# Thirty of the 1875 hop groups of a graph kernel, fetched row by row by SyncE instead of gathered by GpSimd

## The chip, the cores and the metric

One core of one Trainium2 chip. The metric is the device time of one execution in microseconds (us), given as the median of several runs of the same program.

## The reference

A graph of 12500 nodes with 64 features and 400000 edges, sorted by destination. After a layer norm and a relu, three hops run:

```python
for _ in range(K_HOPS):                       # 3
    msg = h[src] * edge_weight[:, None]
    h = jax.ops.segment_sum(msg, dst, num_segments=N_NODES)
```

The result is added to x. A second layer norm and one graph convolution follow: for every edge z = [h[dst], h[src], edge_attr], message sigmoid(z @ Wf + bf) * softplus(z @ Ws + bs), summed by destination, added to h, a last matmul with relu, added to x. The change touches the three hops alone.

## The kernel before

The 400000 edges are 3125 tiles of 128 edges (TILES). Five tiles are a **group** (GROUP), 625 groups are a hop, and five groups are a round (the body of the loops, BODY = 25 tiles). One hop goes over the 625 groups in order; four engines work on each group:

- **POOL** (GpSimd), gather_group, L416: waits until the group's indices are in idx (idx_ready) and until its place in the ring of 25 tiles is free (slot_free, L419), then issues five indirect DMAs, one a tile, each of which gathers 128 rows of 256 bytes from h_table in HBM into gathered[:, tile, 0:64] (L413). In the hops the second half of each tile's 128 columns is not used.
- **ACT**, scale_group, L515: waits for each tile's landing and scales it by the edge weights into msg (L526, which frees the tile's place), after a small copy (L522); then it copies the next indices for this place (L528).
- **PE**, sum_group, L689: one matmul a tile of msg with pick, a 128 x 128 matrix of zeros and ones that sums the edges of a tile by destination rank (L696).
- **DVE**, hop_step, L955: loads the group's five base ranks into registers (L931), makes the picks of the group two places ahead (L926), and adds the five sums of this group to acc at the loaded ranks (L944).

msg and the sums in PSUM have three slots (SLOTS), taken as 0, 1, 2, 0, 1 within a round; pick has five. DVE hands the semaphore sums_added, ACT slot_free, PE sums_ready; all of them count tiles in the order of the hop, with CREDIT = 25 to start from.

After the last addition of a hop, 14 batches turn the sums by rank back into rows of nodes (stage_batch, L425 on POOL and L530 on ACT, turn and spread on PE), and **SP** (SyncE) stores each batch of the new h to h_table (L345 to L349), for which POOL waits before the next hop. In the hops SP does nothing else. In hop 0, POOL gathers ten groups (EARLY = 2 rounds, L443) before two small gathers on which the first ranks depend; SP stores and loads these first ranks (L338, L341) before it enters its hop loop. In the last phase, the convolution, POOL gathers all 3125 tiles again from src_table, and SP loads for each group edge attributes, five windows of 128 rows at an address from registers (load_group, L368: a register load of five values at L369, then L374 and five times L376) and a row block (L363).

Of the kernel before, what the change touches and what calls it, by code (L numbers as in the profile page):

```python
# [18 lines left out]
P = 128  # L19
# [11 lines left out]
HOPS = 3  # L31
# [7 lines left out]
BY_BANK = 4  # L39
EPS = 1e-5  # L40


def build(nc, x, src_t, dst_t, dst_rows, w_t, attr_t, w_f, w_s, b_f, b_s, w_m, b_m, out):
# [5 lines left out]
    GROUPS = TILES // GROUP  # L49
    NT = -(-NODES // P)  # L50
# [22 lines left out]
    with ctx:  # L73
# [103 lines left out]
        first_rank_regs = acc[ROW:ROW + 1, 8 * GROUPS:8 * GROUPS + 8 * NBATCH].bitcast(I32)  # L177
        dst_at = scratch[0:NT, 0:P].bitcast(I32)
# [37 lines left out]
        gather_done = [sem(f"gather_done_{j}") for j in range(BODY)]  # L216
        slot_free = sem("slot_free")
# [86 lines left out]
        def _(sp):  # L304
# [6 lines left out]
            sp.dma_start(src[:, TILES:TILES + BODY], src_t[:, 0:BODY]).then_inc(src_loaded, 16)  # L311
# [32 lines left out]

            with sp.Fori(0, HOPS) as hop:  # L345
                with sp.Fori(0, NBATCH) as b:
# [60 lines left out]
        def _(pool):  # L407
# [35 lines left out]
            for i in range(EARLY):  # L443
                for q in range(GROUPS_IN_BODY):
                    gather_group(0, i, q, h_table, FEAT)
# [18 lines left out]
            with pool.Fori(0, ROUNDS) as i:  # L464
                for q in range(GROUPS_IN_BODY):
                    gather_group(HOPS, i, q, src_table, F2)
# [12 lines left out]
        def _(act):  # L479
# [35 lines left out]
            def scale_group(phase, i, q):  # L515

                r = phase * ROUNDS + i
                g = r * GROUPS_IN_BODY + q
                t = i * BODY + q * GROUP

                act.wait_ge(sums_ready, g * GROUP + (CREDIT - GROUP))
                nc.scalar.copy(msg[:, q % SLOTS, :, FEAT], first_dst[:, bass.ds(t, GROUP)])  # L522
# [5 lines left out]
                nc.scalar.copy(idx[:, q * GROUP:(q + 1) * GROUP], src[:, bass.ds(t + BODY, GROUP)]).then_inc(idx_ready, 1)  # L528
# [21 lines left out]
            with act.Fori(0, HOPS) as hop:  # L550
                with act.Fori(0, ROUNDS) as i:
                    for q in range(GROUPS_IN_BODY):
                        scale_group(hop, i, q)
# [100 lines left out]
        def _(pe):  # L654
# [59 lines left out]
            with pe.Fori(0, HOPS) as hop:  # L714
                with pe.Fori(0, ROUNDS) as i:
                    for q in range(GROUPS_IN_BODY):
                        sum_group(hop, i, q)
# [113 lines left out]
        def _(dve):  # L831
# [140 lines left out]
            def rest_of_hop(hop, first_round):  # L972
                with dve.Fori(first_round, ROUNDS - 1) as i:
                    for q in range(GROUPS_IN_BODY):
                        hop_step(hop, i, q)
                for q in range(GROUPS_IN_BODY):
                    hop_step(hop, ROUNDS - 1, q)
# [4 lines left out]
            with dve.Fori(0, EARLY) as i:  # L982
                for q in range(GROUPS_IN_BODY):
                    hop_step(0, i, q)
# [60 lines left out]
            def edge_sum(i, o):  # L1045
# [3 lines left out]
                for j in range(GROUP):  # L1049
                    dve.wait_ge(gather_done[q * GROUP + j],  # L1050
                                i * (16 * CONV_BODY // GROUPS_IN_BODY) + 16 * (o // GROUPS_IN_BODY + HOPS * ROUNDS + 1))
# [108 lines left out]
```

## Time and profile before

| | us |
|---|---|
| median of three runs | 16289.21 |
| lowest and highest of them | 16282.4, 16319.17 |
| the profiled execution, its own time | 16317.0 |
| its span, from first to last instruction | 16315.2 |
| busy time of POOL, PE, DVE, ACT in it | 11986.4, 9598.9, 7347.0, 5555.9 |
| TensorE's granted clock over the span (share of full speed) | 0.592 |

The span falls into a set-up of some 70 us, three hops of some 4000 us each with about 70 us between their gathers for the turn, a stretch of some 200 us that prepares the convolution, and the convolution, about 4000 us. An engine's busy time counts its instructions alone: the time in which POOL's sequencer prepares the next gather is not in it, and appears as idle time with the word "issue".

### The profile page before, as it was taken

To read this page: it belongs to the slowest core of one execution; us is meant where nothing else is said; L and a number is where in the kernel's file an instruction comes from. 1 tells how busy PE (TensorE), PEld (TensorE's weight loads), DVE (VectorE), ACT (ScalarE), POOL (GpSimd) and SP (SyncE) were. 2 spreads that over 40 slices of the span, in tenths; PEclk is the share of its full clock that TensorE was granted. 3 is DMA by queue.
4 is the path that set the end of the run, shared out by engine and by line. 5 is a ranking of instruction groups with operands and counts; after the bars stand their busy time and mean duration, and the time that the engine had idled before them with its cause. 6 is when DMAs were issued, how large, how long until landed. Compare 5 with 4: busy or idle time off the path is not lost.

```text
span 16315.2 us, 246361 instructions
## 1 busy us (share of the span) xinstructions
PE 9598.9 (59%) x42864; PEld 5533.0 (34%) x42864; DVE 7347.0 (45%) x18757; ACT 5555.9 (34%) x16754; POOL 11986.4 (73%) x12749
## 2 busy tenths in 40 slices
PE   4555555555555555555555555555566767677777
PEld 2222222223222222222322222222246656566666
DVE  4333333333333333333333333333347777777776
ACT  2333333333333333333333333333334444444443
POOL 6777777776777777777677777777747777777775
PEclk5555555555555555555555555555558888888887
DMA  2111111111111111111111111111126666666664
GB/s 58 26 26 26 26 26 26 26 26 30 26 26 26 26 26 26 26 26 26 29 26 26 26 26 26 26 26 26 26 59 173 170 169 170 170 168 170 168 171 119
DMA packets 1068333, 1021.33 MB, mean 63 GB/s; under 512 B 338285, under 2 KB 847373, under 8 KB 1067387
## 3 DMA queue, kind: packets, MB, share of 16 engines
q0 software_dynamic: 400064, 512.85, 15.3%
q1 hardware_dynamic: 667518, 501.20, 11.0%
q10 hardware_dynamic: 416, 4.43, 0.1%
q14 instruction: 322, 2.64, 0.1%
q8 instruction: 13, 0.21, 0.0%
HBM read 983.79 MB, written 33.60 MB: 62 GB/s over the span
## 4 chain that ended last, share of the span: by engine, by line
POOL 63%; issue 25%; DVE 5%; PE 2%; DMA 2%; DVEq 2%; POOLq 1%; ACT 0%; ACTq 0%; SPq 0%
POOL gathered L413 62%; DVE acc L944 1%; DVE psum L1052 1%; DMA gathered<-src_table,idx 1%; PE psum L711 1%; DVEq L931 1%; DVE scratch L1061 1%; DVE scratch L1074 1%; POOLq L434 0%; POOLq L419 0%; POOLq L418 0%; DVEq L944 0%; PE psum L824 0%; POOLq L420 0%; PE psum L782 0%
## 5 line engine op out<-in xcount | busy, mean ns | idle before, releaser
L413 POOL DMA_INDIRECT gathered<-h_table,idx x9375 | 8911.4, 951 | 2957.6 <-issue 2890.6
L696 PE MATMUL psum<-pick,msg 128*65 128x128 f32 x18750 | 6405.2, 445 | 5388.2 <-ACT msg L526 5192.4
L944 DVE TENSOR_TENSOR acc<-acc,psum 65x128 f32 (+1 forms) x12500 | 3532.9, 283 | 6592.2 <-PE psum L696 5263.2
L526 ACT ACTIVATE msg<-gathered,w 128x64 f32<-128x64 f32 x9375 | 3264.5, 348 | 8040.9 <-DMA gathered<-h_table,idx 8040.6
L696 PEld LDWEIGHTS psum<-pick,msg 128*65 128x65 f32 x18750 | 2760.5, 208 | 9032.4 <-issue 7192.2
L413 POOL DMA_INDIRECT gathered<-src_table,idx x3125 | 2997.3, 959 | 1124.4 <-issue 1011.1
L926 DVE TENSOR_TENSOR pick<-psum,rel 128x640 f32<-128x640 f32 x2500 | 2055.2, 822 | 1278.1 <-issue 1275.9
L780 PE MATMUL psum<-w,scratch 128*128 128x128 bf16 x9375 | 1219.7, 248 | 1149.0 <-DVEq L1067 1110.3
L782 PE MATMUL psum<-w_edge,attr 128*128 128x128 f32 x6250 | 1659.6, 354 | 0.0
L780 PEld LDWEIGHTS psum<-w,scratch 128*128 128x128 bf16 x9375 | 874.1, 113 | 1364.6 <-DVEq L1067 1241.9
L782 PEld LDWEIGHTS psum<-w_edge,attr 128*128 128x128 f32 x6250 | 1178.9, 235 | 0.0
L793 PE MATMUL psum<-pick,msg 128*64 128x128 f32 x6250 | 947.1, 293 | 27.1 <-DVE acc L944 6.8
L612 ACT ACTIVATE scratch<-scratch 128x320 f32<-128x320 f32 x625 | 293.7, 470 | 1620.8 <-DVE scratch L1059 1620.8
L793 PEld LDWEIGHTS psum<-pick,msg 128*64 128x64 f32 x6250 | 712.7, 145 | 199.3 <-DVE acc L944 107.8
L617 ACT ACTIVATE scratch<-psum 128x640 f32<-128x640 f32 x625 | 440.1, 704 | 526.0 <-DVE psum L1052 524.6
L1052 DVE TENSOR_TENSOR psum<-psum,gathered 128x640 f32<-128x640 f32 x625 | 515.5, 825 | 88.2 <-DMA gathered<-src_table,idx 78.2
L1059 DVE SCALAR_TENSOR_TENSOR scratch<-psum,scratch 128x320 f32<-128x320 f32 x625 | 307.1, 491 | 516.7 <-issue 514.5
L622 ACT ACTIVATE scratch<-scratch 128x640 f32<-128x640 f32 x625 | 460.6, 737 | 68.3
L619 ACT ACTIVATE scratch<-scratch 128x640 f32<-128x640 f32 x625 | 460.7, 737 | 19.9
L522 ACT COPY msg<-first_dst 128x5 f32 x1875 | 366.1, 195 | 98.1 <-issue 90.0
L1068 DVE TENSOR_TENSOR msg<-scratch 128x320 f32<-128x320 f32 x625 | 311.6, 499 | 189.5 <-DVE psum L1052 188.6
L528 ACT COPY idx<-src 128x5 int32 x1875 | 335.7, 179 | 0.0
(130 smaller groups left out, 2097.5 us busy)
## 6 DMA issues: line engine op xcount, KB each, us to landing
w<-dst_by_rank SPq DMA_DIRECT2D x3125, 96.0 KB
gathered<-h_table,idx POOLq DMA_INDIRECT x9375
first_dst<-rel_rows SPq DMA_DIRECT2D x625, 160.0 KB
gathered<-src_table,idx POOLq DMA_INDIRECT x3125
attr<-attr_t SPq DMA_DIRECT2D x625, 80.0 KB
h_table<-h SPq DMA_DIRECT2D x42, 224.0 KB
src_table<-scratch SPq DMA_DIRECT2D x14, 448.0 KB, 2.7
dst_by_rank<-first_dst SPq DMA_DIRECT2D x8, 672.0 KB, 3.6
```

The lines of the kernel that those rows point to most:

```text
L413: pool.indirect_dma_start(out=out_ap, out_offset=None, in_=table, in_offset=bass.IndirectOffsetOnAxis(ap=index, axis=0)).then_inc(done, 16)
L526: nc.scalar.activation(msg[:, q % SLOTS, j, 0:FEAT], gathered[:, k, 0:FEAT], ACT.Copy, scale=w[:, bass.ds(t + j, 1)]).then_inc(slot_free, 1)
L617: nc.scalar.activation(e, ps_z[s], ACT.Abs).then_inc(act_steps, 1)
L619: nc.scalar.activation(e, e, ACT.Exp, scale=-1.0).then_inc(act_steps, 1)
L622: nc.scalar.activation(lg, e, ACT.Ln, bias=1.0).then_inc(logs_ready, 1)
L696: pe.matmul(ps_sums[q % SLOTS][0:FEAT + 1, j, :], msg[:, q % SLOTS, j, :], pick[:, q, j, :], start=True, stop=True).then_inc(sums_ready, 1)
L780: pe.matmul(ps_z[s][:, j, :], pick_t[:, s, j, :], q_win[:, s, j, n * F2:(n + 1) * F2], start=(n == 0), stop=False)
L782: mm = pe.matmul(ps_z[s][:, j, :], attr[:, s, j * P:(j + 1) * P], w_edge[:, :], start=False, stop=True)
L793: pe.matmul(conv_sums[s][j][0:FEAT], msg[:, s, j, 0:FEAT], pick[:, o % GROUPS_IN_BODY, j, :], start=True, stop=True).then_inc(sums_ready, 1)
L926: v.tensor_tensor(pick[:, s, :, :], numbers.unsqueeze(1).to_broadcast([P, GROUP, P]), rel[:, bass.ds(g * GROUP, GROUP)].unsqueeze(2).to_br ...
L944: v.tensor_tensor(to, to, ps_sum[j][0:height], ALU.add).then_inc(sums_added, 1)
L1052: v.tensor_tensor(ps_z[o % 2], ps_z[o % 2], gathered[:, q * GROUP:(q + 1) * GROUP, :], ALU.add).then_inc(z_ready, 1)
```

## The change

Ten of the 625 groups of a hop, the last ten of the edge list (from group 615 on, SHARED_AT), are no longer gathered by POOL. They are taken up by all engines at ten places spread over the hop: after 3 + 12 rounds (75 groups of POOL's) comes the first, and after each further 12 rounds (60 groups) the next, the tenth at the hop's end. SP fetches their rows: for each of the five tiles it loads the 128 source numbers, eight at a time, from a new table in acc (sync_regs, three partitions, loaded once) into registers and issues one DMA of one row (256 bytes) for each into shared_rows, which are the unused second halves of the first ten tiles of gathered: two halves of five tiles, used in turn. For the first two groups of a hop SP waits for the table h_table alone; for each further one, until the group before it in the same half is scaled. ACT scales a shared group from there (scale_shared), PE and DVE take it with slot 2, and DVE makes its picks two steps ahead as for any other. All counts follow the new order. The loops of a hop are now three rounds written out, and ten stretches of eleven rounds in a loop, one written out and the shared group (hop_order).

```diff
+SHARED = 10
+LEAD = 3
+BY_SYNC = GROUP
+ROWS_IN_LOAD = 8
...
+    POOL_ROUNDS = (GROUPS - SHARED) // GROUPS_IN_BODY
+    STRETCH = (POOL_ROUNDS - LEAD) // SHARED
+    SHARED_AT = POOL_ROUNDS * GROUPS_IN_BODY
+    EVERY = STRETCH * GROUPS_IN_BODY + 1
+    FIRST_SHARED = (LEAD + STRETCH) * GROUPS_IN_BODY
+    assert LEAD + STRETCH * SHARED == POOL_ROUNDS and EARLY < LEAD and SHARED % 2 == 0
...
+        shared_rows = gathered[:, 0:2 * GROUP, FEAT:F2].rearrange("p (s j) f -> p s j f", s=2)
...
+        def hop_order(eng, one_round, shared_group):
+            def stretch(k, s, last):
+                first = k * STRETCH + LEAD
+                with eng.Fori(0, STRETCH - 1) as i:
+                    one_round(first + i, k, False, False)
+                one_round(first + (STRETCH - 1), k, True, last)
+                shared_group(k, s, last)
+            with eng.Fori(0, SHARED // 2 - 1) as i:
+                for s in range(2):
+                    stretch(i * 2 + s, s, False)
+            for s in range(2):
+                stretch(SHARED - 2 + s, s, s == 1)
...
+            def fetch_rows(k, s):
+                for j in range(BY_SYNC):
+                    for c in range(P // ROWS_IN_LOAD):
+                        _, nodes = nc.values_load_multi_w_load_instructions(
+                            sync_regs[j // 2:j // 2 + 1, bass.ds(k * PER_ROW + (j % 2 * P + c * ROWS_IN_LOAD), ROWS_IN_LOAD)],
+                            engines=[SP_ENGINE], min_val=0, max_val=NODES - 1,
+                            skip_runtime_bounds_check_because="sources are below the number of nodes")
+                        for e in range(ROWS_IN_LOAD):
+                            p = c * ROWS_IN_LOAD + e
+                            sp.dma_start(shared_rows[p:p + 1, s, j, :], h_table[bass.ds(nodes[e], 1), :]).then_inc(sync_rows[s][j], 16)
+            sp.wait_ge(sync_loaded, 16)
             with sp.Fori(0, HOPS) as hop:
+                sp.wait_ge(table_ready, (hop + 1) * (16 * NBATCH))
+                sp.sem_inc(sync_passed, 1)
+                for s in range(2):
+                    fetch_rows(s, s)
+                with sp.Fori(1, SHARED // 2) as i:
+                    for s in range(2):
+                        sp.wait_ge(slot_free, hop * TILES + i * (2 * EVERY * GROUP)
+                                   + (((s - 2) * EVERY + FIRST_SHARED + 1) * GROUP + CREDIT))
+                        sp.sem_inc(sync_passed, 1)
+                        fetch_rows(i * 2 + s, s)
...
-            def gather_group(phase, i, q, table, width):
-                g = (phase * ROUNDS + i) * GROUPS_IN_BODY + q
+            def gather_group(g, n, q, table, width):
                 pool.wait_ge(idx_ready, g + 1)
-                pool.wait_ge(slot_free, g * GROUP + GROUP)
+                pool.wait_ge(slot_free, n * GROUP + GROUP)
                 pool.sem_inc(pool_passed, 1)
                 for j in range(GROUP):
                     k = q * GROUP + j
                     gather(gathered[:, k, 0:width], table, idx[:, k:k + 1], gather_done[k])
+
+            def gather_round(hop, r, k):
+                for q in range(GROUPS_IN_BODY):
+                    g = r * GROUPS_IN_BODY + q
+                    gather_group(hop * SHARED_AT + g, hop * GROUPS + g + k, q, h_table, FEAT)
...
-                with pool.Fori(first_round, ROUNDS) as i:
-                    for q in range(GROUPS_IN_BODY):
-                        gather_group(hop, i, q, h_table, FEAT)
+                for r in range(first_round, LEAD):
+                    gather_round(hop, r, 0)
+
+                hop_order(pool, lambda r, k, end, last: gather_round(hop, r, k), lambda k, s, last: None)
...
+            def scale_shared(hop, k, s):
+                n = hop * GROUPS + k * (STRETCH * GROUPS_IN_BODY + 1) + (LEAD + STRETCH) * GROUPS_IN_BODY
+                t = (k + SHARED_AT) * GROUP
+                act.wait_ge(sums_ready, n * GROUP + (CREDIT - GROUP))
+                nc.scalar.copy(msg[:, SLOTS - 1, :, FEAT], first_dst[:, bass.ds(t, GROUP)])
                 for j in range(GROUP):
-                    k = q * GROUP + j
-                    act.wait_ge(gather_done[k], r * 16 + 16)
-                    nc.scalar.activation(msg[:, q % SLOTS, j, 0:FEAT], gathered[:, k, 0:FEAT], ACT.Copy,
+                    act.wait_ge(sync_rows[s][j], hop * (SHARED // 2 * 16 * P) + (k - s) * (8 * P) + 16 * P)
+                    nc.scalar.activation(msg[:, SLOTS - 1, j, 0:FEAT], shared_rows[:, s, j, :], ACT.Copy,
                                          scale=w[:, bass.ds(t + j, 1)]).then_inc(slot_free, 1)
...
-            def sum_group(phase, i, q):
-
-                n0 = ((phase * ROUNDS + i) * GROUPS_IN_BODY + q) * GROUP
+            def sum_group(n, slot, numbers):
+                n0 = n * GROUP
                 pe.wait_ge(sums_added, n0 + (CREDIT - GROUP))
                 for j in range(GROUP):
                     pe.wait_ge(slot_free, n0 + (CREDIT + j + 1))
                     pe.wait_ge(pick_ready, n0 + (j + 1))
-                    pe.matmul(ps_sums[q % SLOTS][0:FEAT + 1, j, :], msg[:, q % SLOTS, j, :], pick[:, q, j, :],
+                    pe.matmul(ps_sums[slot][0:FEAT + 1, j, :], msg[:, slot, j, :], pick[:, numbers, j, :],
                               start=True, stop=True).then_inc(sums_ready, 1)
+            def sum_round(hop, r, k):
+                for q in range(GROUPS_IN_BODY):
+                    sum_group(hop * GROUPS + r * GROUPS_IN_BODY + k + q, q % SLOTS, q)
+            def sum_shared(hop, k):
+                sum_group(hop * GROUPS + k * (STRETCH * GROUPS_IN_BODY + 1) + (LEAD + STRETCH) * GROUPS_IN_BODY,
+                          SLOTS - 1, SLOTS - 1)
...
-            def hop_step(hop, i, q):
-                g = i * GROUPS_IN_BODY + q
+            def hop_step(hop, g, n, slot, ahead):
                 ranks = load_bases(g)
-                if not isinstance(i, int) or g + 2 < GROUPS:
-                    make_picks(g + 2, (q + 2) % GROUPS_IN_BODY, iota_ps)
-                add_sums(hop * TILES + g * GROUP, ranks, FEAT + 1, [ps_sums[q % SLOTS][:, j, :] for j in range(GROUP)])
+                if ahead is not None:
+                    make_picks(ahead[0], ahead[1], iota_ps)
+                add_sums(hop * TILES + n * GROUP, ranks, FEAT + 1, [ps_sums[slot][:, j, :] for j in range(GROUP)])
+            def hop_round(hop, r, k, end, last):
+                for q in range(GROUPS_IN_BODY):
+                    g = r * GROUPS_IN_BODY + q
+                    ahead = (g + 2, (q + 2) % GROUPS_IN_BODY)
+                    if end and q == GROUPS_IN_BODY - 2:
+                        ahead = (k + SHARED_AT, SLOTS - 1)
+                    if end and q == GROUPS_IN_BODY - 1:
+                        ahead = None if last else (g + 1, 0)
+                    hop_step(hop, g, g + k, q % SLOTS, ahead)
+            def hop_shared(hop, k, last):
+                ahead = None if last else ((k * STRETCH + (LEAD + STRETCH)) * GROUPS_IN_BODY + 1, 1)
+                hop_step(hop, k + SHARED_AT, k * (STRETCH * GROUPS_IN_BODY + 1) + (LEAD + STRETCH) * GROUPS_IN_BODY,
+                         SLOTS - 1, ahead)
```

Left out are the new arguments and semaphores, the form of scale_round (scale_group with the new counts), the calls, and the host's reordering of the source numbers into sync_src.

In POOL's code (h_table is the table in HBM), a hop's loop before, after the first hop's two small gathers:

```order
L434 UNCONDITIONAL_BRANCH
L434 ISA
L419 ISA
L413 DMA gathered<-h_table,idx 128x64 x5
L418 REGISTER_ALU
L419 ISA
L413 DMA gathered<-h_table,idx 128x64 x5
```

and where a stretch ends in the changed kernel, its last round's last group and the next stretch's start:

```order
L476 REGISTER_ALU
L477 ISA
L472 DMA gathered<-h_table,idx 128x64 x5
L318 UNCONDITIONAL_BRANCH
L318 ISA
L477 ISA
L472 DMA gathered<-h_table,idx 128x64 x5
```

The gathers keep their form, with the waits' line L419 now L477; at the place of the shared group POOL has nothing.

In SP's code, between the load of the first ranks into acc and the store of h, before:

```order
L341 DMA acc<-first_rank_dram 1x14x7
L345 UNCONDITIONAL_BRANCH
L346 UNCONDITIONAL_BRANCH
L346 ISA
L348 ISA
L348 DMA h_table<-h 128x7x64
```

and in the changed kernel, up to the second row of the first block of eight:

```order
L378 DMA acc<-first_rank_dram 1x14x7
L394 UNCONDITIONAL_BRANCH
L394 ISA
L385 TENSOR_LOAD acc
L391 ISA
L391 DMA gathered<-h_table 1x64
L391 ISA
L391 DMA gathered<-h_table 1x64
```

From here 80 such blocks follow for each group, two groups ahead of an inner loop and two in it; in the loop an ISA row of L385 stands ahead of each register load. The store of h comes behind that loop.

## Rows read from the trace of the kernel before

**Rows 1.** the page: shares of the span in the chain that ended last
```profile
POOL 63%; issue 25%; DVE 5%; PE 2%; DMA 2%; DVEq 2%; POOLq 1%; ACT 0%; ACTq 0%; SPq 0%
```

**Rows 2.** the page, groups: count | busy us, mean ns | idle before, releaser
```profile
L413 POOL DMA_INDIRECT gathered<-h_table,idx x9375 | 8911.4, 951 | 2957.6 <-issue 2890.6
```

**Rows 3.** busy time of each engine in a stretch of each hop
```profile
core 0: us, PE busy (x) PEld busy (x) DVE busy (x) ACT busy (x) POOL busy (x), PEclk, DMA share, GB/s
300.00:3900.00 3600.00, 1961.25 (x5732) 842.86 (x5732) 1286.91 (x3441) 1115.72 (x4013) 2726.36 (x2867) 0.50 0.14 26
4200.00:7900.00 3700.00, 2010.47 (x5878) 863.94 (x5876) 1319.71 (x3528) 1143.55 (x4113) 2804.86 (x2939) 0.50 0.14 26
8200.00:11900.00 3700.00, 2028.02 (x5928) 871.64 (x5928) 1330.69 (x3558) 1153.38 (x4147) 2797.06 (x2964) 0.50 0.14 26
```

**Rows 4.** timeline, first hop: start, us, engine, line, [idle before]
```profile
2000.58 0.35 ACT L526 ACTIVATE msg<-gathered,w 128x64 f32<-128x64 f32 x1 [0.73 <-DMA gathered<-h_table,idx]
2000.70 1.94 DVE L944 TENSOR_TENSOR acc<-acc,psum 65x128 f32 x5 [2.62 <-PE psum L696]
```

**Rows 5.** timeline of SP, last phase; then its register load (min/median/max)
```profile
12301.57 2.42 SPq L376 DMA_DIRECT2D w<-dst_by_rank  x5
12304.48 0.33 SPq L363 DMA_DIRECT2D first_dst<-rel_rows  x1
12305.74 0.33 SPq L374 DMA_DIRECT2D attr<-attr_t  x1
...
L369 SPq TENSOR_LOAD <-acc x481: 514/520/537, 12305.0 to 15324.9; - x161
```

**Rows 6.** SP's three one-row DMAs in the set-up, by line: ns
```profile
L316 SPq DMA_DIRECT2D w_edge<-b_f x1: 285/285/285, 38.3 to 38.3; - x1
...
L317 SPq DMA_DIRECT2D w_edge<-b_s x1: 246/246/246, 38.7 to 38.7; - x1
...
L319 SPq DMA_DIRECT2D w_out<-b_m x1: 436/436/436, 39.5 to 39.5; - x1
```

**Rows 7.** register loads of ACT (three values) and DVE (five), by line
```profile
L296 ACTq TENSOR_LOAD <-acc x70: 696/705/1100, 4006.0 to 16235.1; - x70
...
L931 DVEq TENSOR_LOAD <-acc x2500: 578/590/850, 92.1 to 16188.1; - x193
```

**Rows 8.** timelines of POOL, ACT and DVE between the first hops
```profile
4000.01 0.95 POOL L413 DMA_INDIRECT gathered<-h_table,idx  x1 [0.30 <-issue]
...
4002.58 0.35 ACT L526 ACTIVATE msg<-gathered,w 128x64 f32<-128x64 f32 x1 [0.96 <-DMA gathered<-h_table,idx]
...
4003.88 1.94 DVE L944 TENSOR_TENSOR acc<-acc,psum 65x128 f32 x5 [4.04 <-PE psum L696]
...
4071.91 0.98 POOL L413 DMA_INDIRECT gathered<-h_table,idx  x1 [17.60 <-issue]
```

**Rows 9.** timelines of POOL and SP at the first hop's start
```profile
74.92 0.95 POOL L413 DMA_INDIRECT gathered<-h_table,idx  x1 [0.30 <-issue]
...
149.95 0.88 SPq L341 DMA_DIRECT2D acc<-first_rank_dram  x1
```

**Rows 10.** timelines of DVE and ACT working off a backlog
```profile
95.73 1.94 DVE L944 TENSOR_TENSOR acc<-acc,psum 65x128 f32 x5 [1.65 <-PE psum L696]
98.31 0.82 DVE L926 TENSOR_TENSOR pick<-psum,rel 128x640 f32<-128x640 f32 x1 [0.64 <-issue]
99.05 1.94 DVE L944 TENSOR_TENSOR acc<-acc,psum 65x128 f32 x5
...
95.30 1.30 ACT L526 ACTIVATE msg<-gathered,w 128x64 f32<-128x64 f32 x5
```

**Rows 11.** the page, DMA queue: packets, MB, share of 16 engines
```profile
q1 hardware_dynamic: 667518, 501.20, 11.0%
```

**Rows 12.** timeline of DVE where the last phase's loop jumps back
```profile
12450.12 0.49 DVE L1059 SCALAR_TENSOR_TENSOR scratch<-psum,scratch 128x320 f32<-128x320 f32 x1 [3.88 <-issue]
...
12455.91 0.49 DVE L1059 SCALAR_TENSOR_TENSOR scratch<-psum,scratch 128x320 f32<-128x320 f32 x1 [0.49 <-issue]
```

More of the change, by code:

```diff
@@ L39, with build @@
 BY_BANK = 4
+SHARED = 10
+LEAD = 3
+BY_SYNC = GROUP
+ROWS_IN_LOAD = 8
 EPS = 1e-5
-def build(nc, x, src_t, dst_t, dst_rows, w_t, attr_t, w_f, w_s, b_f, b_s, w_m, b_m, out):
+def build(nc, x, src_t, sync_src, dst_t, dst_rows, w_t, attr_t, w_f, w_s, b_f, b_s, w_m, b_m, out):
     NODES, FEAT = x.shape
@@ L177, in build @@
         first_rank_regs = acc[ROW:ROW + 1, 8 * GROUPS:8 * GROUPS + 8 * NBATCH].bitcast(I32)
+        SYNC_AT = 3 * TILES
+        PER_ROW = 2 * P
+        sync_regs = acc[ROW + 4:ROW + 7, SYNC_AT:SYNC_AT + SHARED * PER_ROW].bitcast(I32)
         dst_at = scratch[0:NT, 0:P].bitcast(I32)
@@ L216, in build @@
         gather_done = [sem(f"gather_done_{j}") for j in range(BODY)]
+        sync_rows = [[sem(f"sync_rows_{n}_{j}") for j in range(BY_SYNC)] for n in range(2)]
+        sync_loaded = sem("sync_loaded")
+        sync_passed = sem("sync_passed")
         slot_free = sem("slot_free")
@@ L442, in _ @@
             pool.wait_ge(table_ready, 16 * NBATCH)
-            for i in range(EARLY):
-                for q in range(GROUPS_IN_BODY):
-                    gather_group(0, i, q, h_table, FEAT)
+            for r in range(EARLY):
+                gather_round(0, r, 0)
             pool.wait_ge(at_ready, 1)
@@ L513, in _, with scale_round @@
             nc.scalar.copy(rows_stage[0:TILES - FULL * P, FULL, :], ps_rows[0:TILES - FULL * P, FULL, :]).then_inc(rows_staged, 1)
[L515 to L522, printed above, removed]
+            def scale_round(hop, r, k, last):
+                for q in range(GROUPS_IN_BODY):
+                    n = hop * GROUPS + r * GROUPS_IN_BODY + k + q
+                    t = r * BODY + q * GROUP
+                    act.wait_ge(sums_ready, n * GROUP + (CREDIT - GROUP))
+                    nc.scalar.copy(msg[:, q % SLOTS, :, FEAT], first_dst[:, bass.ds(t, GROUP)])
+                    for j in range(GROUP):
+                        at = q * GROUP + j
+                        act.wait_ge(gather_done[at], (hop * POOL_ROUNDS + r) * 16 + 16)
+                        nc.scalar.activation(msg[:, q % SLOTS, j, 0:FEAT], gathered[:, at, 0:FEAT], ACT.Copy,
+                                             scale=w[:, bass.ds(t + j, 1)]).then_inc(slot_free, 1)
+                    following = q * GROUP if last else t + BODY
+                    nc.scalar.copy(idx[:, q * GROUP:(q + 1) * GROUP], src[:, bass.ds(following, GROUP)]).then_inc(idx_ready, 1)
@@ L550, in _ @@
             with act.Fori(0, HOPS) as hop:
-                with act.Fori(0, ROUNDS) as i:
-                    for q in range(GROUPS_IN_BODY):
-                        scale_group(hop, i, q)
+                for r in range(LEAD):
+                    scale_round(hop, r, 0, False)
+                hop_order(act, lambda r, k, end, last: scale_round(hop, r, k, last),
+                          lambda k, s, last: scale_shared(hop, k, s))
                 act.wait_ge(sums_added, (hop + 1) * TILES + CREDIT)
@@ L714, in _ @@
             with pe.Fori(0, HOPS) as hop:
-                with pe.Fori(0, ROUNDS) as i:
-                    for q in range(GROUPS_IN_BODY):
-                        sum_group(hop, i, q)
+                for r in range(LEAD):
+                    sum_round(hop, r, 0)
+                hop_order(pe, lambda r, k, end, last: sum_round(hop, r, k), lambda k, s, last: sum_shared(hop, k))
                 batches(pe, [turn_batch, spread_batch], hop * NBATCH)
@@ L953, in make_spread @@
                 ins.then_inc(spread_ready, 1)
-            def hop_step(hop, i, q):
-                g = i * GROUPS_IN_BODY + q
+            def hop_step(hop, g, n, slot, ahead):
                 ranks = load_bases(g)
-                if not isinstance(i, int) or g + 2 < GROUPS:
-                    make_picks(g + 2, (q + 2) % GROUPS_IN_BODY, iota_ps)
-                add_sums(hop * TILES + g * GROUP, ranks, FEAT + 1, [ps_sums[q % SLOTS][:, j, :] for j in range(GROUP)])
+                if ahead is not None:
+                    make_picks(ahead[0], ahead[1], iota_ps)
+                add_sums(hop * TILES + n * GROUP, ranks, FEAT + 1, [ps_sums[slot][:, j, :] for j in range(GROUP)])
+            def hop_round(hop, r, k, end, last):
+                for q in range(GROUPS_IN_BODY):
+                    g = r * GROUPS_IN_BODY + q
[9 more added lines that the diff above has]
+                         SLOTS - 1, ahead)
             dve.wait_ge(rel_copied, len(chunks))
@@ L972, in rest_of_hop @@
             def rest_of_hop(hop, first_round):
[L973 to L977, printed above, removed]
+                for r in range(first_round, LEAD):
+                    hop_round(hop, r, 0, False, False)
+                hop_order(dve, lambda r, k, end, last: hop_round(hop, r, k, end, last),
+                          lambda k, s, last: hop_shared(hop, k, last))
                 batches(dve, [make_spread], hop * NBATCH)
@@ L981, in _ @@
             begin_hop(0)
-            with dve.Fori(0, EARLY) as i:
-                for q in range(GROUPS_IN_BODY):
-                    hop_step(0, i, q)
+            for r in range(EARLY):
+                hop_round(0, r, 0, False, False)
             first_ranks()
@@ L1137, in cols, with sync_rows_of @@
         return np.ascontiguousarray(np.asarray(a).reshape(-1, P).T)
+    def sync_rows_of(a):
+        tiles = np.asarray(a).reshape(-1, GROUP, P)[-SHARED:]
+        tiles = np.concatenate([tiles, tiles[:, GROUP - 1:]], 1)
+        return np.ascontiguousarray(tiles.reshape(SHARED, 3, 2 * P).transpose(1, 0, 2).reshape(3, -1))
     arrays = {
```

12 lines of the change are left out of this document (8 added, 4 removed).

## The prediction

> **What bounds the kernel now.** I read the page's chain first: 63% of the span is POOL and 25% "issue", the gap in front of each of its gathers [rows 1]. The list of groups counts 9375 gathers from h_table in the hops, 951 ns each, with 2957.6 us of idle time before them of which 2890.6 is "issue": POOL waits for nobody [rows 2]. The stretches inside the three hops give the pace: 2867, 2939 and 2964 gathers in 3600, 3700 and 3700 us, together 8770 in 11000 us, **1.254 us each**; DMA is 14% busy there, PE 55%, DVE 36% and ACT 31% [rows 3]. The timeline shows why nothing else matters: ACT is idle 0.73 for the next landing, DVE 2.6 us for a group's last matmul [rows 4]. A hop's time is its number of gathers times 1.254, plus the 72 us between hops.
>
> **What is removed.** Ten of 625 groups leave POOL in each hop: 3 x 10 x 5 = 150 gathers, 150 x 1.254 = **188 us** off the path, if their rows are there in time.
>
> **What is added on SP, and whether it is in time.** SP now fetches those 50 tiles a hop as 6400 single rows: 80 blocks per group, each one register load and eight times an address operation and a DMA. No row of this trace shows a one-row DMA at a computed address, so I build it. Five window loads at computed addresses take 2.42 us from first start to last end, the last being 0.33: (2.42 - 0.33) / 4 = 0.522 a step, so 0.189 beside the DMA's own 0.333 [rows 5]. The three one-row DMAs of the set-up took 0.285, 0.246 and, right behind a 64-row one, 0.436 [rows 6]. I take 0.265, the mean of the first two, as their queue is as calm as a hop's; 0.246 is the low end, and 0.333 (the 128-row form) the high one, as 0.436 belongs to a queue filled by larger transfers. Step: 0.454. For the register load, the DMA at 12304.48 ends at 12304.81 and the next starts at 12305.74: 0.93, less 0.189, less some 0.07 for a register operation ahead of a wait, leaves 0.67 with five values, of which the load itself is 0.52 [rows 5]. With eight values it is 0.67 if the time is fixed and 0.67 + 3 x 0.104 = 0.98 if it goes by values. ACT's load of three takes 0.705 and DVE's of five 0.590 [rows 7], so the count is not what sets it, and I take 0.67.
> Block: 8 x 0.454 + 0.67 = 4.30; group: 80 x 4.30 = **344 us**. Low end 8 x 0.435 + 0.67 = 4.15, 332 us; high end 8 x 0.522 + 0.98 = 5.16, 412 us.
>
> The deadlines: shared group k is due after 75 + 60k groups of POOL's, 470 + 376k us after a hop's start, so the tenth at 3857, and with the 3 us that ACT trails at a hop's end [rows 8] at 3860. SP starts the first two at once; from the third on it waits until the same half of the buffer is scaled, two shared groups earlier, so it has 2 x 376 us for each. At 344 us the tenth would end at the latest at 3440 without waiting, or, held back by its wait, 344 us after the eighth is used at 3104, again near 3450: some 400 us early. Unhindered, ten groups must take under 3860, or 386 us each. In hop 0 SP starts only behind first_rank_regs, at 150.8, while POOL's stream begins at 73.7 (its second gather is at 74.92) [rows 9]: ten groups must take under 3785, 378 us each. So the limit is 0.59 us a row against my 0.54. Behind SP's waits nothing is queued but its own fetches and the h_table stores, which come after the hop's last addition anyway.
>
> **A rule against it.** The rows price a DMA's issue at 0.246 to 0.333 and I use those. The Trainium skill (DMA: Bandwidth & Descriptors, "Why a DMA increments its semaphore by 16 and not by 1", its table on what came before the faster path) gives 512 sequencer cycles per DmaMemcpy, 0.427 us at the 1.2 GHz that it has for SP's sequencer (Advanced Engine Details and Errata, Clock Domains); the group would then take 448 us and the kernel would be some 1755 us slower. Against it stands that the window loads take 0.33 here [rows 5].
>
> **What the others pay.** ACT, PE and DVE handle 625 groups as before. Only the order changes: a shared group finds its data there and comes as a lump. The start of hop 0, where a backlog is worked off, prices it: DVE's groups follow each other every 3.3 us (95.73, then 99.05) against POOL's 6.27, and ACT scales five tiles in 1.30 [rows 10]. A lump of 3.3 us is gone after one or two groups. POOL's wait lets it run four groups, 25 us, past a shared group that is not yet scaled, so I cost this at nothing; without that cover it would be 3.3 us for each of 30 groups. The picks made for slot 2 stand in the same places of DVE's steps, and cost the same 0.82. The last shared group ends the hop and is covered by nothing: after the additions that now end it at 4005.8 comes one more round of register load and five additions (3.3 less the 0.82 of picks and some gaps), **2.7 us**, three times: 8 us [rows 8, 10]. The bounds of this are 0 and 10. The one new set-up DMA is an issue of SP's of at most 0.436 [rows 6], ahead of its wait for h: nothing. The rows themselves load a DMA system that is 14% busy; q1's 667518 packets took 11.0% of 16 engines' span, 43 ns each [rows 11], so the 19200 rows and as many semaphore packets, even if all fell to one engine, would be 1650 us of that engine's 12000: it delays single landings, for which ACT waits and POOL does not.
>
> **Sum.** Against the profiled execution's own 16317.0: 16317 - 188 + 8 = 16137, and 3 us for jumps (below): 16140. The median of the runs, 16289.2, lies 28 lower than the profiled one: **16112 us**.
>
> **Rivals.**
> *SP too slow (ends slower).* Above 378 us a group hop 0 ends late by 10F - 3785, above 386 each other hop by 10F - 3860, POOL idle meanwhile. It eats the 180 us of gain at F = 389.5, which is **0.609 us a row**, and past it costs 30 us for each us of F. At 412 it is 335 + 2 x 260 = 855, less 180: 16964 us. For it: only 13% lie between my rate and that point, and two prices in it are borrowed. Against it: both have to sit at their high ends together; with one alone F is 369 (load by values) or 388 (DMA 0.333, 45 us faster than before, 16244).
> *Jumps on POOL.* Its hop code now has an outer loop around pairs of stretches, 3 jumps back a hop and one of the hop loop itself. DVE's ten-group body in the last phase shows what a jump back over much code costs: 3.88 idle where the next group has 0.49 [rows 12]. Twelve such on POOL would be 41 us: 16150. Against it: POOL's body is far smaller than DVE's, and its pace over 8770 gathers, 350 jumps back among them [rows 3], leaves no room for a cost of today's, whose size the inner loop keeps; so I put 3 us. The Trainium skill (Runtime: NRT & Kernel Launch, "Instruction fetch mechanics") says that a taken branch out of the fetched window stalls while straight code is prefetched; by that DVE, ACT and PE would stall too, under cover of their idle time, and SP's long straight run of rows would not.
> *SP a little late.* F between 378 and 389: between 16112 and 16289. That the groups would not leave POOL at all is no case: the order of its code shows them gone.
>
> **Chances.** SP in time, 16112: 0.73. Jumps or a slower POOL, near 16150: 0.05. SP a little late: 0.05, of which 0.02 still faster by over 0.2% (33 us, about what a measurement of this kernel tells from none) and 0.03 within it. SP too slow: 0.17, all slower. So faster 0.80, same 0.03, slower 0.17. The range leaves out the last case: from 16085 (no tail, no jumps, and run spread) to 16290, which holds the other 0.83. A DMA of 0.27 instead of 0.265 changes nothing in it: up to the limit SP's rate costs no time, beyond it very much.
>
> **What would show it.** In the profile after: 9225 gathers from h_table at the same 951 ns and 0.30 gap; a hop's gathers start about 60 us sooner than the one before did (the second hop's, at 4071.91 [rows 8], at about 4012); 19200 one-row DMAs on SP, a step of 0.45 between them; SP waiting on ACT's scaling from the fourth group on; ACT's wait on them near nothing. I am wrong if ACT waits for gathered<-h_table from SP for tens of us, if POOL's idle time is put down to ACT, if the step is over 0.5, or if POOL's gap grows past 0.30 beside SP's traffic.

## The result, and the profile after

The changed kernel takes **17434.33 us** (median of 4 runs, 17432.13 to 17465.04) against 16288.23 us (16282.4 to 16319.17): the ratio is 1.0709, 95% interval [1.0695, 1.0723]. It is 1146 us slower, where the prediction had 176 us faster and a range that ended at 16290. The rival "SP too slow" is what came, at a higher price than its own upper end.

The page after, the chain that ended last, by engine and by line, and two of its groups:

```profile
SPq 59%; issue 20%; POOL 14%; DMA 2%; DVE 2%; PE 2%; DVEq 0%; POOLq 0%; ACT 0%; ACTq 0%
...
L472 POOL DMA_INDIRECT gathered<-h_table,idx x9225 | 8765.6, 950 | 4031.4 <-issue 2821.2
...
L603 ACT ACTIVATE msg<-gathered,w 128x64 f32<-128x64 f32 x150 | 42.0, 338 | 1817.4 <-DMA gathered<-h_table 1816.8
```

Before, 63% of the chain was POOL [rows 1]; now 59% is SP's sequencer. The gathers are 150 fewer and cost the same 950 ns, but POOL is idle for 4031 us before them instead of 2958 [rows 2], and what is added is not "issue". ACT waits 1816.8 us for the rows that SP fetches.

The waits of POOL and of ACT in the changed kernel (us in total, times, longest), those that name the shared groups:

```profile
POOL gathered L472 <- ACT msg L590: 776.5, 56, 55.6
POOL gathered L472 <- ACT msg L603: 358.7, 10, 52.6
...
ACT msg L603 <- DMA gathered<-h_table: 1816.8, 27, 76.0
```

POOL stands still for 776.5 + 358.7 = 1135 us, waiting for ACT to free places of the ring. That is the loss. L590 is the scaling of ordinary groups, L603 that of shared ones; both stand behind the same wait of ACT. 27 of the 30 shared groups come late.

The timelines of POOL and ACT around the ninth shared group of the first hop:

```profile
3958.31 0.95 POOL L472 DMA_INDIRECT gathered<-h_table,idx  x1 [0.30 <-issue]
4013.59 0.95 POOL L472 DMA_INDIRECT gathered<-h_table,idx  x1 [54.33 <-ACT msg L590]
...
4012.44 0.35 ACT L603 ACTIVATE msg<-gathered,w 128x64 f32<-128x64 f32 x1 [75.26 <-DMA gathered<-h_table]
4012.80 0.20 ACT L586 COPY msg<-first_dst 128x5 f32 x1
4012.99 1.30 ACT L590 ACTIVATE msg<-gathered,w 128x64 f32<-128x64 f32 x5
```

POOL ran on past it by the four groups that its wait lets it, about 25 us (it was some 3 us ahead when ACT stopped), then stood for 54.33 us; ACT had stood for 75.26 us. When the last row lands, ACT scales the tile and goes on with five tiles in 1.30, the backlog as [rows 10] showed it.

SP's register loads and its one-row DMAs, by line (ns min/median/max), which no row of before showed:

```profile
L385 SPq TENSOR_LOAD <-acc x2400: 1828/1837/2129, 151.3 to 13122.5; - x185
...
L391 SPq DMA_DIRECT2D gathered<-h_table x19200: 224/225/328, 153.4 to 13127.4; - x198
```

Two consecutive blocks of eight rows on SP:

```profile
554.46 3.13 SPq L391 DMA_DIRECT2D gathered<-h_table  x8
...
559.73 3.13 SPq L391 DMA_DIRECT2D gathered<-h_table  x8
```

The step from row to row is (3.13 - 0.225) / 7 = 0.415 us, under the 0.454 of the prediction. A block takes 559.73 - 554.46 = 5.27 us against 4.30, because **the load of eight values takes 1.84 us** (1.93 in this first group, of which more at the last experiment). How long a group takes over many of them is read from ACT's scaling of the second and of the tenth shared group of hop 0:

```profile
1007.36 0.35 ACT L603 ACTIVATE msg<-gathered,w 128x64 f32<-128x64 f32 x1 [71.74 <-DMA gathered<-h_table]
...
4440.13 0.35 ACT L603 ACTIVATE msg<-gathered,w 128x64 f32<-128x64 f32 x1 [72.18 <-DMA gathered<-h_table]
```

(4440.13 - 1007.36) / 8 = 429 us a group, 5.36 a block on the average, where hop 0 allowed 378. In the other two hops a group starts every 427 us. With F, the time of a group, near 428, the prediction's own formula gives (4280 - 3785) + 2 x (4280 - 3860) - 180 = +1155, so 17444; 17434 was measured. The formula held, the rate that went into it did not.

Outside POOL's stops nothing moved. The group of its gathers in 1700 us of the second hop, from 7050 to 8750 (count | busy, mean ns | idle before, releasers):

```profile
L472 POOL DMA_INDIRECT gathered<-h_table,idx x1180 | 1126.3, 954 | 561.0 <-issue 356.2 <-ACT msg L590 154.7 <-ACT msg L603 49.1
```

(1126.3 + 356.2) / 1180 = 1.256 us a gather, the pace of [rows 3]; the four stops of this stretch, 154.7 + 49.1 = 204 us, come on top.

### The profile page after: what moved, and what is told of

It is laid out like the page before. It is cut to its first block, busy times and chain, and to the rows that moved or that the text cites. A ratio compares the mean times of both kernels' runs of the same rounds, so it can differ in the third digit from the quotient of the medians.

```text
span 17430.3 us, 308249 instructions
## 1 busy us (share of the span) xinstructions
PE 9326.9 (54%) x42864; PEld 5597.5 (32%) x42864; DVE 7347.4 (42%) x18757; ACT 5478.2 (31%) x16724; POOL 11838.9 (68%) x12599
## 4 chain that ended last, share of the span: by engine, by line
SPq 59%; issue 20%; POOL 14%; DMA 2%; DVE 2%; PE 2%; DVEq 0%; POOLq 0%; ACT 0%; ACTq 0%
SPq L391 33%; SPq L385 26%; POOL gathered L472 14%; DMA gathered<-src_table,idx 2%; PE psum L796 1%; DVE psum L1150 1%; DVE acc L1029 0%; DMA dst_by_rank<-first_dst 0%; DVEq L1016 0%; SPq L343 0%; PE psum L820 0%; PE psum L829 0%; POOLq L477 0%; PE psum L909 0%; DMA dst_by_rank<-scratch 0%
## 5 line engine op out<-in xcount | busy, mean ns | idle before, releaser
L472 POOL DMA_INDIRECT gathered<-h_table,idx x9225 | 8765.6, 950 | 4031.4 <-issue 2821.2
L773 PE MATMUL psum<-pick,msg 128*65 128x128 f32 x18750 | 6152.2, 440 | 6787.0 <-ACT msg L590 4650.1
L773 PEld LDWEIGHTS psum<-pick,msg 128*65 128x65 f32 x18750 | 2845.0, 209 | 10093.9 <-issue 8485.8
L590 ACT ACTIVATE msg<-gathered,w 128x64 f32<-128x64 f32 x9225 | 3150.5, 347 | 7264.1 <-DMA gathered<-h_table,idx 7260.9
L603 ACT ACTIVATE msg<-gathered,w 128x64 f32<-128x64 f32 x150 | 42.0, 338 | 1817.4 <-DMA gathered<-h_table 1816.8
L586 ACT COPY msg<-first_dst 128x5 f32 (+1 forms) x1845 | 360.7, 196 | 280.1 <-PE psum L773 161.7
```

Of the source, the lines that this page charges most:

```text
L472: pool.indirect_dma_start(out=out_ap, out_offset=None, in_=table, in_offset=bass.IndirectOffsetOnAxis(ap=index, axis=0)).then_inc(done, 16)
L773: pe.matmul(ps_sums[slot][0:FEAT + 1, j, :], msg[:, slot, j, :], pick[:, numbers, j, :], start=True, stop=True).then_inc(sums_ready, 1)
```

## The experiments

The table of source numbers in acc begins at column SYNC_AT = 3 x 3125 = 9375, that is 12 bytes past a multiple of 16. The table of base ranks from which DVE and SP load five values [rows 5, 7] begins at column 0 and goes in steps of eight. Three theories of the 1.84 us:

- **A, position:** a load that starts at a multiple of 16 bytes takes four values at once; else each value is paid alone.
- **B, value by value:** there is no unit of 16 bytes; each value is paid by itself, about 0.104 us where the load is aligned and more where it is not, so that the time is a straight line in the number of values.
- **C, place, traffic or count:** the higher partitions of the table, the one-row DMAs beside it, or the count of eight itself slow the load, and position plays no part.

The first four runs below were made on a chip on which the kernel before took 16345.41 us (16314.36 to 16354.33, 7 runs).

**The same kernel, its table moved by one column** to a multiple of 16 bytes:

```diff
-        SYNC_AT = 3 * TILES
+        SYNC_AT = 3 * TILES + 1
```

> The change with its table of source numbers one element later in acc (from element 9376 instead of 9375 of each row), so that each block of eight starts at a multiple of 32 bytes. Theory A (a register load fetches 16 aligned bytes at once, and one value at a time where it is not aligned): the load falls from 1.84 us to about 0.5, a group from 427 us to 80 x (3.26 + 0.5 + 0.24) = 320 us, SP is in time, no wait of POOL's, about 16110 us. Theory B (each value costs about 0.104 us where aligned): load 0.82, group 346 us, also about 16110. Theory C (the place, partitions 100 to 102, or the count of eight sets it): load still 1.84, time 17434.

Measured: 16158.4 us (16103.16 to 16159.66, 4 runs), ratio **0.9889 [0.9873, 0.9906]**, 187 us faster than before. The load by line, the page's group of gathers, POOL's two waits, and SP's wait on the half of the buffer:

```profile
L385 SPq TENSOR_LOAD <-acc x2400: 685/693/990, 152.5 to 11384.0; - x185
```

```profile
L472 POOL DMA_INDIRECT gathered<-h_table,idx x9225 | 8767.6, 950 | 2915.9 <-issue 2841.2
```

```profile
POOL gathered L472 <- ACT msg L590: 4.6, 15, 0.3
POOL gathered L472 <- ACT msg L603: 3.0, 10, 0.3
...
SPq L403 <- ACT msg L603: 169.9, 5, 42.2
```

One column makes the difference between 1.84 and 0.69 us a load, and between 1.1% faster and 7.1% slower. POOL's 1135 us of stops are 7.6. Now SP is early and waits for ACT (L403), of which the list of waits of the changed kernel has nothing. It does so five times: at the eighth to tenth group of the second hop and the last two of the third, later than the prediction's "from the fourth group on". The place (partitions 100 to 102), the traffic and the count are as before, so C falls here. B stands: it expected 0.82 us for this load, A about 0.5, and 0.69 lies between them. From its first one-row DMA to its last a group takes 335 us (the group times below are read in the same way).

A stretch inside the first hop, beside [rows 3]; then the timeline of POOL at the first turn between hops, beside [rows 8]:

```profile
300.00:3900.00 3600.00, 1968.45 (x5824) 860.06 (x5824) 1305.69 (x3496) 1126.29 (x4066) 2726.20 (x2867) 0.50 0.14 27
```

```profile
3938.11 0.95 POOL L472 DMA_INDIRECT gathered<-h_table,idx  x1 [0.30 <-issue]
...
4013.06 0.98 POOL L472 DMA_INDIRECT gathered<-h_table,idx  x1 [18.34 <-issue]
```

POOL makes the same 2867 gathers in 3600 us: neither SP's rows nor the new jumps cost it anything. PE, DVE and ACT do more in the same time (x3496 against x3441 on DVE), as they take 625 groups in the time of 615. The turn takes 4013.06 - 3938.11 = 74.95 us against 71.90: a tail of 3.0, predicted 2.7. The second hop starts at 4013.06, predicted about 4012.

The gathers of the last phase, before and in this run:

```profile
L413 POOL DMA_INDIRECT gathered<-src_table,idx x3125: 940/945/1467, 12150.9 to 16177.6; - x196
...
L472 POOL DMA_INDIRECT gathered<-src_table,idx x3125: 940/944/1436, 11972.3 to 15992.6; - x196
```

All three hops together save 12150.9 - 11972.3 = 178.6 us, where the prediction's sum had 177. The rest of the 187 is spread from run to run; the last phase itself takes as long as before within 7 us.

**Four values a load, where the table was** (12 bytes past):

```diff
-ROWS_IN_LOAD = 8
+ROWS_IN_LOAD = 4
```

> The change with four values a register load instead of eight, table as it was (misaligned). Theories A and B (values one at a time): load 4 x 0.23 = 0.92 us, a block of four 1.63 + 0.92 + 0.24 = 2.79, a group 446 us, about 30 x 19 = 570 us slower than the change, near 18000. Theory C by count: with four values the load falls to 0.5 or less, a group to 380 us or less, near 16150. If the load has a fixed cost of most of its 1.84: a group 590 us, near 22300.

Measured: 18400.23 us (one run). The load, and POOL's waits:

```profile
L385 SPq TENSOR_LOAD <-acc x4800: 1028/1037/1301, 150.9 to 14086.7; - x192
```

```profile
POOL gathered L472 <- ACT msg L590: 1320.9, 65, 87.0
POOL gathered L472 <- ACT msg L603: 665.2, 11, 84.0
```

Four misplaced values take 1.04, eight 1.84: 0.20 each. A and B had expected 0.92 and about 18000 us: the part that each load has whatever its count was left out there. Twice as many loads make a group 457 to 460 us long. At 460 in hop 0 and 457 after, the formula gives 815 + 2 x 710 - 180 = +2055, 18400 on this chip: the slope past the limit is right over a second point.

**The table at a multiple of 8 bytes but not of 16:**

```diff
-        SYNC_AT = 3 * TILES
+        SYNC_AT = 3 * TILES + 3
```

> The change with its table three elements later (from 9378): blocks of eight start at a multiple of 8 bytes but not of 16. Theory A: still 1.84 us or at best 2 + 1 + 2 fetches, near 1.2; theory B with a unit of 8 bytes: as in the aligned run. Theory C: 1.84.

Measured: 17466.22 us (one run), 1121 above before. The load:

```profile
L385 SPq TENSOR_LOAD <-acc x2400: 1828/1837/2154, 150.6 to 13121.8; - x185
```

The same 1.837 to the nanosecond as at 12 bytes past. Half an alignment gives nothing: of A's two branches the dear one holds, and a B with a unit of 8 bytes falls.

**The kernel before, with its bases for DVE and SP moved by one column**, so that what [rows 5, 7] show is tried by itself:

```diff
-        base_regs = acc[ROW:ROW + 1, 0:8 * GROUPS].bitcast(I32)
-        first_rank_regs = acc[ROW:ROW + 1, 8 * GROUPS:8 * GROUPS + 8 * NBATCH].bitcast(I32)
+        base_regs = acc[ROW:ROW + 1, 1:8 * GROUPS + 1].bitcast(I32)
+        first_rank_regs = acc[ROW:ROW + 1, 8 * GROUPS + 8:8 * GROUPS + 8 * NBATCH + 8].bitcast(I32)
```

> The kernel before with the base ranks one element later in acc (and the first ranks behind them moved by eight), so that each block of five starts 4 bytes past a multiple of 32; count and partition as they were. Theories A and B: the load of five rises on SP from 0.52 to about 5 x 0.23 = 1.15 us and on DVE from 0.59 to about 1.4; the hops stay at their time (DVE idle 2.6 us a group), the convolution may grow by up to 0.8 x 625 = 500 us. Theory C: 0.52 and 0.59 as before, 16289.

Measured: 16572.02 us (one run), 227 above before. SP's and DVE's loads of five:

```profile
L369 SPq TENSOR_LOAD <-acc x625: 1067/1072/1288, 12245.3 to 16419.4; - x157
```

```profile
L931 DVEq TENSOR_LOAD <-acc x2500: 1179/1184/1430, 91.6 to 16442.9; - x193
```

0.520 becomes 1.072 on SP and 0.590 becomes 1.184 on DVE, with no one-row DMA near (A and B had expected 1.15 and 1.4): the price of position is not one of the change, nor of SP. The hops do not feel it (2868 gathers in 300 to 3900 us), since DVE has 2.6 us to spare a group there [rows 4]. The convolution does. Its chain, by engine:

```profile
POOL 52%; issue 26%; DVE 12%; DVEq 7%; PE 2%; POOLq 1%; DMA 1%; ACT 0%; ACTq 0%; SPq 0%
```

DVE's sequencer is now 7% of the chain instead of 2% [rows 1], and of 12300 to 16190 us POOL starts 2901 gathers where the kernel before starts 3070.

The next three runs were made beside the kernel before at 16300.85 us (16288.94 to 16322.52, 7 runs).

**The loads by themselves.** The kernel before with 16 kinds of register load on SP in hop 0, each 16 times and each followed by a one-row DMA that uses a value; nothing is left out. One kind of the sixteen:

```diff
+            for c in range(16):
+                use(c, 3, nc.values_load_multi_w_load_instructions(table[:, c * 16 + 0:c * 16 + 4], **how)[1])
```

> The kernel before; in hop 0, where SP has nothing to do, it makes 16 x 16 register loads from partition 96 of acc, each with a one-row DMA that uses its first value: 1, 2, 3, 4, 5, 7, 8 and 16 values from a multiple of 64 bytes, then 1, 4, 5, 8 from one element past it, 4 and 8 from two past, 4 and 8 from three past. Theory A (16 aligned bytes at once): 4 and 8 aligned near each other, 16 the next step up; 3 dearer than 4; all shifted loads about 0.23 us a value. Theory B (by value, 0.1 aligned): a straight line over the aligned counts, 3 cheaper than 4. Theory C (partition): eight aligned values here cost less than the 0.69 of partitions 100 to 102. The time itself stays that of before.

Measured: 16306.88 us (one run), so the added work costs no time that can be told. The loads by line. From a multiple of 16 bytes, in order 1, 2, 3, 4, 5, 7, 8 and 16 values:

```profile
L354 SPq TENSOR_LOAD <-acc x16: 488/498/648, 152.1 to 167.3; - x16
...
L356 SPq TENSOR_LOAD <-acc x16: 702/702/709, 168.3 to 185.7; - x16
...
L358 SPq TENSOR_LOAD <-acc x16: 894/897/909, 186.9 to 207.6; - x16
...
L360 SPq TENSOR_LOAD <-acc x16: 522/524/542, 208.9 to 223.7; - x16
...
L362 SPq TENSOR_LOAD <-acc x16: 740/743/769, 224.7 to 243.1; - x16
...
L364 SPq TENSOR_LOAD <-acc x16: 1143/1150/1163, 244.3 to 268.5; - x16
...
L366 SPq TENSOR_LOAD <-acc x16: 749/754/802, 270.1 to 288.7; - x16
...
L368 SPq TENSOR_LOAD <-acc x16: 1197/1202/1210, 290.0 to 314.9; - x16
```

From one column past it, 4, 5 and 8 values:

```profile
L372 SPq TENSOR_LOAD <-acc x16: 1092/1097/1103, 332.4 to 355.8; - x16
...
L374 SPq TENSOR_LOAD <-acc x16: 1288/1297/1304, 357.3 to 384.0; - x16
...
L376 SPq TENSOR_LOAD <-acc x16: 1894/1897/1909, 385.8 to 421.2; - x16
```

This settles it for A. **Three values (0.897) are dearer than four (0.524)**, seven (1.150) than eight (0.754) and almost as dear as sixteen (1.202), which no line by count allows: B falls. C, which wanted eight aligned values here below the 0.69 of partitions 100 to 102, is not met either. Counted in accesses, four whole values at a multiple of 16 bytes are one, a value by itself is one: 1, 2, 3 accesses take 0.498, 0.702, 0.897; two fours 0.754; four fours 1.202; eight singles 1.897. For these loads, each straight behind a one-row DMA, that is about 0.30 and 0.20 for each single, 0.22 to 0.23 for each four. Two and three columns past gave the same 1.096 and 1.897 as one.

By the rows a single value costs 0.20 us. The Trainium skill (Runtime: NRT & Kernel Launch, "Instruction fetch mechanics") puts a register load at about 200 ns a register even in bulk; "The launch sequence" on the same page of the Trainium skill has such loads read from HBM, where the loads here read SBUF. The rows here come out near that figure where the values are misplaced, and not where they are placed, as four then cost 0.22 together, and for this kernel the measurement decides.

**Four values a load at the right place** (the kernel with SYNC_AT moved by one, and):

```diff
-ROWS_IN_LOAD = 8
+ROWS_IN_LOAD = 4
```

> The aligned change with four values a load: twice as many loads. With 0.45 to 0.5 us a load, a block of four is 1.63 + 0.5 + 0.24 = 2.37 and a group 380 us, at the limits that the prediction gave (378 in hop 0, 386 later): the time is that of the aligned run with eight, at most 20 us more, although SP works 45 us longer for each of 30 groups. If SP's rate cost time below the limit too, it would be up to 1350 us slower.

Measured: 16138.79 us (16120.45 to 16143.16, 4 runs), ratio 0.9893 [0.9877, 0.991]. The load by line:

```profile
L385 SPq TENSOR_LOAD <-acc x4800: 460/468/816, 150.8 to 11639.1; - x192
```

Its loads start at every 16 bytes, half of them not at a multiple of 32, and all are quick: 16 bytes is the unit. A group takes 365 to 369 us, less than the 380 expected and under the limit of 378, and no time is lost. That agrees with the limit, and no run lies between 369 and 427 to place it closer.

**Sixteen values a load at the right place:**

```diff
-ROWS_IN_LOAD = 8
+ROWS_IN_LOAD = 16
```

> The aligned change with sixteen values a load. A load of about 1.0 us, a group 40 x (6.53 + 1.0 + 0.24) = 311 us against 335: SP is more in time still, and the kernel's time is that of the aligned run with eight, within 0.1%.

Measured: 16122.23 us (16110.61 to 16137.27, 4 runs), ratio 0.9884 [0.9868, 0.9901]. The load takes 1.140 us and a group 317. From 335 to 367 or 317 us a group, the ratios' intervals overlap, and the last phase of all three starts within 3 us (11972.3, 11974.4 and 11973.8): below the limit SP's rate is worth nothing, as predicted. All three kept the gain; the kernel with sixteen has the most room under the limit.

**Why 0.52 in [rows 5] but 0.74 for the same five values behind a one-row DMA?** The kernel before with three loads of five in a row on SP, then three one-row DMAs, 16 times (L351 to L353), and two in a loop with the address in a register (L360, L361); nothing is left out:

```diff
+            for c in range(16):
+                one = nc.values_load_multi_w_load_instructions(table[:, c * 16:c * 16 + 5], **how)[1]
+                two = nc.values_load_multi_w_load_instructions(table[:, c * 16 + 8:c * 16 + 13], **how)[1]
+                three = nc.values_load_multi_w_load_instructions(table[:, c * 16 + 24:c * 16 + 29], **how)[1]
```

> The kernel before; in hop 0, SP makes loads of five values, all from multiples of 16 bytes: three in a row at constant addresses ahead of three one-row DMAs, 16 times, then two in a row at an address from a register, 16 times, in a loop. It asks why an aligned load of five took 0.743 us in the run with 256 loads and 0.520 in the last phase of the kernel before. If a load straight behind a one-row DMA waits for something of that DMA, the first of three takes 0.74 and the two behind it about 0.52. If the kind of address sets it, all three at constants take 0.74 and both in the loop 0.52. If the phase of the kernel sets it (POOL gathers 256-byte rows in the hops, 512-byte rows later), all five take 0.74.

Measured: 16311.41 us beside 16283.27 (one run each). The first load, straight behind a DMA, and the second; and the first in the loop:

```profile
L351 SPq TENSOR_LOAD <-acc x16: 745/774/814, 151.9 to 200.4; - x16
...
L352 SPq TENSOR_LOAD <-acc x16: 512/514/527, 152.7 to 201.2; - x16
...
L360 SPq TENSOR_LOAD <-acc x16: 513/518/692, 204.9 to 252.5; - x16
```

A load of five straight behind a one-row DMA takes 0.26 us more. In the loop the first load stands behind the loop's jump and a wait, and is quick. The address in a register costs nothing.

The 0.26 is not the price for every count. In the first two groups of a hop of the changed kernel each load stands straight behind a DMA, later ones behind a register operation of 0.05 us. Three loads of the first group:

```profile
L385 SPq TENSOR_LOAD <-acc x3: 1927/1927/1933, 552.4 to 562.9; - x3
```

That is 0.09 more than the median of 1.837. In the aligned runs the medians of the first group and of the third are 0.78 and 0.69 with eight values, 0.56 and 0.47 with four: 0.09 again. So the fit above holds only for loads straight behind a DMA. Without one, four aligned values take 0.47 and five 0.51, four misplaced 1.04 and five 1.07: the fifth value adds 0.04 there and not 0.20. Why it does, and what the load waits for behind a DMA, stays open; the price of position does not hang on it.

## Why the prediction was wrong, point by point

- **What bounds the kernel, and the saving: right.** 150 gathers left, POOL's pace did not change, and once SP was in time the kernel was 187 us faster (0.9889), 178.6 of it in the hops, with 188 less 8 less 3 predicted.
- **The step that failed: "the count is not what sets it, and I take 0.67"**, the term of the register load in the block, mis-sized. 0.67 around a load of 0.52 was taken from a load of five at column 0; the load of eight at column 9375 took 1.84, with what surrounds it 5.27 - 8 x 0.415 = 1.95 instead of 0.67. That is 80 x 1.28 = 102 us a group. Its upper end failed too: 3 x 0.104 took five values' time as five equal parts, but five values from a multiple of 16 bytes are two accesses, and eight misplaced ones eight.
- The rows at hand spoke against it. ACT's load of *three* took 0.705 and SP's of *five* 0.520 [rows 7, 5]; I read "not by count" out of that and stopped, instead of asking what made three dearer than five. On SP three singles are dearer than one four and a single (0.897 against 0.743); ACT's own load was not varied. And the table's own start, 3 x 3125, stood in the code.
- **One-row DMA: high, no harm.** 0.225 against 0.265, the step 0.415 against 0.454, so 25 us a group too much. The Trainium skill (DMA: Bandwidth & Descriptors, "Why a DMA increments its semaphore by 16 and not by 1") has 512 sequencer cycles for a DmaMemcpy before the faster path; the 0.427 us that the prediction made of it is an estimate. The DMA's own row is 0.225 here; only the whole step from row to row, address operations and gaps included, is near it with 0.415. By that rule I had F = 448, near the 429 measured, but the two agree by chance: with the address operations put on top, it set the DMA 0.20 too high where the load was 1.3 too low.
- **Deadlines and slope: borne out.** 378 and 386 us a group, 30 us lost for each us above. Groups of 317, 335 and 367 us lose nothing, 428 gives 17444 against 17434, and 457 to 460 gives 18400 against 18400.
- **Tail, picks, lumps, cover: right.** 3.0 us a hop against 2.7, no stop of POOL on ACT beyond 7.6 us in all once SP is in time. The 2.7 itself is not what its words add up to, as 3.3 less 0.82 is already under 2.5; the slip is worth 1 us in all.
- **Jumps on POOL, contention: right to put near nothing.** 2867 gathers in 3600 us in both, and "issue" before a gather is 2841.2 / 9225 = 0.308 us against 2890.6 / 9375 = 0.308. But the 3.88 us that priced this rival [rows 12] is not what a jump over so much code costs as such. DVE's waits at that line, before and in the changed kernel, where the same loop of the last phase has the same jumps back:

```profile
DVE scratch L1059 <- issue: 514.5, 623, 4.6
...
DVE scratch L1157 <- issue: 334.2, 623, 1.0
```

The longest is 1.0 instead of 4.6. What made the jumps dear before and cheap after was not tried.
- **The rival with 0.17** had the mechanism, the limit and the slope, and only its upper end, 412, was too low, for the same reason. ACT's 0.705 for three is 0.235 a value; eight at that price are 1.88, a block of 3.63 + 2.03 and F = 453, so an upper end taken from that row would have put the limit inside the bounds of the load alone.

## What to carry to other kernels

Before register loads stand in a loop that has a deadline, look at the address of every one: start each table at a multiple of 16 bytes, step it by multiples of 16 bytes, and take whole fours; one column can be worth a factor of 2.6 in the load. When an engine off the critical path gets work with a deadline, work out the limit and slope first; here the likely rate was 9% under the limit and a part of it had no row of its own form, and 0.17 was too little for missing it. And when two rows differ against the order that one expects (three values dearer than five), that difference is the next thing to explain, not a reason to drop the question.

## What the runs showed of the hardware that was not expected

- Register loads from SBUF on SP, straight behind a one-row DMA: 0.22 to 0.23 us for four values at a multiple of 16 bytes, 0.20 us for each single value, over about 0.30 that each load has. DVE's are as sensitive to position (0.590 to 1.184 for five).
- A load straight behind a one-row DMA on the same queue takes 0.26 us more where it has five values (0.774 against 0.514), 0.09 where it has four or eight (0.56 against 0.47, 0.78 against 0.69).
- The same loop of DVE jumps back with 3.88 us idle in one kernel [rows 12] and at most 1.0 in the other.
- A one-row DMA of 256 bytes takes SP 0.225 us to issue, less than the 0.246 to 0.436 of the set-up and the 0.333 of the 128-row ones [rows 5, 6], and 6400 of them a hop disturb POOL's gathers in nothing that can be read.
